# Expert results added to sums in memory by indirect DMA, instead of gathered for each token

### Which function is being tuned?

```python
x = x + 0.5 * ffn0(layernorm(x))              # ternary
x = x + attention0(layernorm(x))              # latent, 16 heads, 4 x 512 tokens
x = x + 0.5 * ffn0(layernorm(x))
x = x + 0.5 * experts(layernorm(x))           # <- the change
x = x + attention1(layernorm(x))              # 16 heads of 128
x = x + 0.5 * experts(layernorm(x))           # <- the change

def experts(x):                                # T = 2048, TOP_K = 8, E = 48 kept of 128, CAP = 96
    logits = where(old_to_new == -1, -inf, x @ gate_weight.T)
    top_v, top_i = top_k(softmax(logits), 8);  top_v = top_v / sum(top_v)
    flat_e, flat_w, tok = old_to_new[top_i].reshape(-1), top_v.reshape(-1), repeat(arange(T), 8)
    pos = place of the request in its expert's queue, in token order
    valid = pos < CAP                          # 16384 requests, only 48 * 96 = 4608 slots
    xb[flat_e, pos] = x[tok]
    g, u = split(xb @ gate_up_proj)            # 256 -> 2 x 96
    out = (silu(g) * u) @ down_proj            # 96 -> 256
    return zeros.at[tok].add(out[flat_e, pos] * flat_w * valid)
```

### Which lines change?

Each row that is dispatched is 308 words long instead of 256: the normalised token, 48 gate weights (scaled by 0.5 and by the inverse of the splitting scales) and the token's number. A blank slot has weights of 0 and the number of a spare row behind the 2048. The experts multiply each result row by the weight that came with it, half of the rows on ScalarE and half on VectorE, and GpSimd adds the 96 rows of one expert to one of two sums in memory (2144 x 256 each) with an accumulating indirect DMA; even experts go to one sum, odd ones to the other. Each of them waits for the one before it on the same sum. `combine` loads both sums with plain DMAs and adds them to x. The search for the weight of each slot on VectorE goes. There are two sets of slot rows and sums, one for each layer; the first is cleared in `prepare`, the second in 14 pieces between the transposes of the second attention. The row buffers of the experts are a ring of 5, loaded under a semaphore of their own, and the loops of `experts` are unrolled.

```diff
+ROW = D + E + 4
+ACCS = 2
+EC = 4
...
+def fill_blanks(eng, d, G, moe, filled, parts):
+
+
+    E_STEP = E // 4
+    for i in parts:
+        if i < 4:
+            rows = d["rows"][moe].rearrange("(e s) i -> s e i", s=CAP)[:, i * E_STEP:(i + 1) * E_STEP]
+            eng.dma_start(rows, G["blank_rows"][:, :, :]).then_inc(filled, 16)
+        else:
+            a, m = divmod(i - 4, ACCS)
+            to = d["sums"][moe][m]
+            if a < 4:
+                eng.dma_start(to[a * S:(a + 1) * S].rearrange("(p r) i -> p (r i)", p=P), G["blank_sums"][:, :]).then_inc(filled, 16)
+            else:
+                eng.dma_start(to[T:T + CAP], G["blank_sums"][0:CAP, 0:D]).then_inc(filled, 16)
+
+
+BLANKS = 4 + 5 * ACCS
...
+            sp.wait_ge(blank_made, 3)
+            fill_blanks(sp, d, G, 0, G["filled"], range(BLANKS))
...
                     for t in range(g * TPB, (g + 1) * TPB):
                         moved(pool, G["live"], scattered, due, t, t == 0, lambda at: pool.indirect_dma_start(
-                            out=d["scratch_a"], out_offset=bass.IndirectOffsetOnAxis(ap=G["slot"][:, at:at + 1], axis=0),
-                            in_=h[:, t * D:(t + 1) * D], in_offset=None, bounds_check=SLOTS - 1, oob_is_err=False))
+                            out=d["rows"][route - 1], out_offset=bass.IndirectOffsetOnAxis(ap=G["slot"][:, at:at + 1], axis=0),
+                            in_=h[:, t, :], in_offset=None, bounds_check=SLOTS - 1, oob_is_err=False))
 
                 for g in range(B):
                     pool.wait_ge(idx_ready, FREE + g + 1)
+                    pool.wait_ge(rows_ready, g + 1)
...
-                    ch.link(last)
-                    ch.link(dve.tensor_tensor(prob[:, :, :], prob[:, :, :], taken, ALU.mult))
-
-                    ch.link(dve.tensor_tensor(same[:, :, :, :], key[:, :, :].unsqueeze(2).to_broadcast([P, TPB, TOPK, E]),
-                                              keyt[:, :, :].unsqueeze(3).to_broadcast([P, TPB, TOPK, E]), ALU.is_equal))
-                    ch.link(dve.tensor_tensor(same[:, :, :, :], same[:, :, :, :],
-                                              prob[:, :, :].unsqueeze(2).to_broadcast([P, TPB, TOPK, E]), ALU.mult))
-                    ch.link(dve.tensor_reduce(G["slot_w"][:, dyn(g * TPB * TOPK, TPB * TOPK)], same[:, :, :, :].rearrange("p j k e -> p (j k) e"), X, ALU.add))
+                        last = dve.tensor_scalar(h[:, dyn(g * TPB + j, 1), D:D + E].rearrange("p a e -> p (a e)"), prob[:, j, :],
+                                                 den[:, j:j + 1], 0.5 / (W_SCALE * HID_SCALE), ALU.mult, ALU.mult)
+                    last.then_inc(rows_ready, 1)
...
-        xs = [sb(f"xs{i}", [CAP, EC, D], F32, c) for i in range(RING)]
+        xs = [sb(f"xs{i}", [CAP, EC, ROW], F32, c) for i in range(XRING)]
...
+        def weight_of(n, m):
+
+            at = D + n * EC + m
+            return xs[n % XRING][:, m, at:at + 1]
...
+            for n in range(NCH):
+                i = n % RING
+                if n >= RING:
+                    sp.wait_ge(w_lo, n - RING + 1)
+                for m in range(EC):
+                    sp.dma_start(gu[i][:, m], gu_d[n, :, m]).then_inc(loaded[i], 16)
+                sp.dma_start(dn[i][:, :, :], dn_d[n]).then_inc(loaded[i], 16)
+                if n >= XRING:
+                    for m in range(ACCS):
+                        sp.wait_ge(summed[m], 16 * (EC // ACCS) * (n - XRING + 1))
+                sp.dma_start(xs[n % XRING][:, :, :], xs_d[n]).then_inc(rows_in[n % XRING], 16)
...
+            down(NCH - 1)
+
+        def free_rows(eng, n):
+
+            if n >= RING:
+                for m in range(ACCS):
+                    eng.wait_ge(summed[m], 16 * (EC // ACCS) * (n - RING + 1))
...
-                n = it * RING + i
+            def out(n):
+                act.wait_ge(y_mm, n + 1)
+                free_rows(act, n)
+                for m in range(EC // 2):
+                    last = act.activation(ys[n % RING][:, m, :], y_ps[0:CAP, m, :], ACT.Copy, scale=weight_of(n, m))
+                last.then_inc(ys_act, 1)
...
-                    split_rows(*after(it, i))
-                n = it * RING + i
+            def out(n):
+                dve.wait_ge(y_mm, n + 1)
+                free_rows(dve, n)
+                for m in range(EC // 2, EC):
+                    last = dve.tensor_scalar(ys[n % RING][:, m, :], y_ps[0:CAP, m, :], weight_of(n, m), None, ALU.mult)
+                last.then_inc(ys_dve, 1)
...
+        @block.gpsimd
+        def _(pool):
+
+
+            for n in range(NCH):
+                for m in range(EC):
+                    e = n * EC + m
+                    if m == 0:
+                        pool.wait_ge(ys_act, n + 1)
+                    if m == EC // 2:
+                        pool.wait_ge(ys_dve, n + 1)
+                    acc = e % ACCS
+                    if e >= ACCS:
+                        pool.wait_ge(summed[acc], 16 * (e // ACCS))
+                    pool.indirect_dma_start(
+                        out=d["sums"][moe][acc],
+                        out_offset=bass.IndirectOffsetOnAxis(ap=xs[n % XRING][:, m, D + E:D + E + 1].bitcast(U32), axis=0),
+                        in_=ys[n % RING][:, m, :], in_offset=None, bounds_check=T + CAP - 1, oob_is_err=True,
+                        compute_op=ALU.add).then_inc(summed[acc], 16)
+            for acc in range(ACCS):
+                pool.wait_ge(summed[acc], 16 * E // ACCS)
...
+        def rows_of(flat, g):
+            return flat.rearrange("(t p) d -> p t d", p=P)[:, g * TPB:(g + 1) * TPB]
+
+        @block.sync
+        def _(sp):
+            for g in range(NG):
+                if weights:
+                    if g >= 2:
+                        sp.wait_ge(low, g - 1)
+                    sp.dma_start(view[g], src[g]).then_inc(raw_in[g], 16)
+                if g >= YR:
+                    sp.wait_ge(added, ACCS * (g - YR + 1))
+                for m in range(ACCS):
+                    sp.dma_start(y[g % YR][m][:, :].rearrange("p (t d) -> p t d", d=D),
+                                 rows_of(d["sums"][moe][m][0:T], g)).then_inc(loaded[g][m], 16)
+            if out is not None:
+                stored = s("stored")
+                for g in range(NG):
+                    sp.wait_ge(added, (g + 1) * ACCS)
+                    sp.dma_start(rows_of(out, g),
+                                 G["x"][:, g * TPB * D:(g + 1) * TPB * D].rearrange("p (t d) -> p t d", d=D)).then_inc(stored, 16)
+                sp.wait_ge(stored, 16 * NG)
 
...
+            for g in range(NG):
+                xg = G["x"][:, g * TPB * D:(g + 1) * TPB * D]
+                for m in range(ACCS):
+                    dve.wait_ge(loaded[g][m], 16)
+                    if m:
+                        dve.wait_ge(added, g * ACCS + m)
+                    dve.tensor_tensor(xg, xg, y[g % YR][m][:, :], ALU.add).then_inc(added, 1)
+                if weights:
+                    dve.wait_ge(high, g + 1)
+                    dve.scalar_tensor_tensor(parts[g][:, :, 1, :], view[g], W_SCALE, parts[g][:, :, 0, :],
+                                             ALU.mult, ALU.subtract).then_inc(low, 1)
...
-            if latent:
-                sp.wait_ge(zeros_out, 16 * ZEROS)
+                if not latent and g % 2 == 1 and g // 2 < BLANKS:
+                    fill_blanks(sp, d, G, 1, filled, (g // 2,))
+            sp.wait_ge(filled, 16 * BLANKS)
```

More of the change, by code:

```diff
@@ L763, in experts @@
         dn_d = d["downT"].rearrange("(n m) i o -> n i m o", m=EC)
[L764 to L788, removed]
+        xs_d = d["rows"][moe].rearrange("(n m s) i -> n s m i", m=EC, s=CAP)
+        LOADS = 16 * (EC + 1)
+        def weight_of(n, m):
+            at = D + n * EC + m
+            return xs[n % XRING][:, m, at:at + 1]
@@ L790, in _ @@
         @block.sync
         def _(sp):
[L792 to L805, removed]
@@ L809, in _, with turn @@
         @block.tensor
         def _(pe):
-            def turn(it, i):
-                pe.wait_ge(loaded[i], LOADS * (it + 1))
-                pe.wait_ge(xT_lo, FREE + it * RING + i)
+            def turn(n):
+                i = n % RING
+                pe.wait_ge(rows_in[n % XRING], 16 * (n // XRING + 1))
+                if n >= 1:
+                    pe.wait_ge(xT_lo, n)
                 for m in range(EC):
                     for k in range(KD):
-                        last = pe.transpose(t_ps[:, m, k * CAP:(k + 1) * CAP], xs[i][:, m, k * P:(k + 1) * P],
+                        last = pe.transpose(t_ps[:, m, k * CAP:(k + 1) * CAP], xs[n % XRING][:, m, k * P:(k + 1) * P],
@@ L843, in down @@
                 last.then_inc(y_mm, 1)
[L845 to L856, removed]
+            turn(0)
+            for n in range(NCH):
+                if n + 1 < NCH:
+                    turn(n + 1)
+                up(n)
+                if n >= 1:
+                    down(n - 1)
@@ L858, in _, with split_rows, split_up @@
```

(116 more changed lines are left out.)

194 lines of the change are left out of this document (65 added, 129 removed).

### What does the profiler show before the change?

The page is one execution under the profiler, slowest core; times in us unless marked ns, Lnnn a source line. Parts: engine busy times, 40 slices in busy tenths (PEclk is TensorE's granted clock), DMA queues, the critical chain, the costliest instruction groups (busy, mean ns, idle before and its releaser), DMA issues. The chain is left out here.

```text
span 1712.3 us, 29248 instructions
## 1 busy us (share of the span) xinstructions
PE 1140.0 (67%) x10124; PEld 796.6 (47%) x10132; DVE 1165.6 (68%) x2505; ACT 688.5 (40%) x1645; POOL 668.6 (39%) x895
## 2 busy tenths in 40 slices
PE   2746999999753057100699999999999985006700
PEld 1533566666442047100366666666666664006600
DVE  4456999999786556555477777777777755836633
ACT  0234666665321057401444445444554443006700
POOL 1033555555425600483233333333333332650065
PEclk9768999999965568655799999999999996558955
DMA  6002888686601199630144333343333430129832
GB/s 215 0 0 51 172 167 183 128 151 127 124 1 46 65 243 274 240 102 2 32 77 78 75 73 71 78 78 73 74 72 78 75 66 0 74 68 281 230 90 82
DMA packets 421352, 176.17 MB, mean 103 GB/s; under 512 B 351722, under 2 KB 415110, under 8 KB 420064
## 3 DMA queue, kind: packets, MB, share of 16 engines
q1 hardware_dynamic: 412384, 155.55, 40.1%
q0 software_dynamic: 8832, 18.91, 3.2%
HBM read 67.40 MB, written 28.31 MB: 56 GB/s over the span
## 5 line engine op out<-in xcount | busy, mean ns | idle before, releaser
L1427 POOL TENSOR_SCALAR p_hl_<-p_,rinv_ 128x512 f16<-128x512 f32 (+3 forms) x256 | 197.5, 771 | 22.0
L1427 POOL TENSOR_SCALAR p_hl<-p,rinv 128x512 f16<-128x512 f32 (+3 forms) x256 | 165.4, 646 | 22.0
L1305 ACT ACTIVATE p_<-s_ps_,nmax_ 128x512 f32<-128x512 f32 (+3 forms) x256 | 131.8, 526 | 103.7 <-DVE nmax_ L1347 103.6
L1305 ACT ACTIVATE p<-s_ps,nmax 128x512 f32<-128x512 f32 (+3 forms) x256 | 131.6, 526 | 102.8 <-DVE nmax L1347 102.8
L1360 DVE SCALAR_TENSOR_TENSOR p_hl_<-p_,rinv_s_,p_hl_ 128x512 f16<-128x512 f32 (+3 forms) x256 | 143.9, 563 | 38.0 <-POOL p_hl_ L1427 31.0
L1425 POOL TENSOR_SCALAR rinv_s_<-rinv_ 128x4 f32<-128x4 f32 x64 | 14.2, 222 | 345.3 <-DVE rinv_ L1352 340.2
L1212 PE MATMUL s_ps_<-kTh,qT_ 128*128 128x512 f16 (+3 forms) x768 | 132.8, 305 | 17.0 <-DVE kTh L1341 15.5
L1360 DVE SCALAR_TENSOR_TENSOR p_hl<-p,rinv_s,p_hl 128x512 f16<-128x512 f32 (+3 forms) x256 | 142.3, 613 | 1.7 <-POOL p_hl L1427 1.7
L1212 PE MATMUL s_ps<-kT,qT 128*128 128x512 f16 (+3 forms) x768 | 131.0, 300 | 8.4 <-ACT p L1305 8.4
L1347 DVE TENSOR_REDUCE nmax_<-s_ps_ 128x1 f32<-128x512 f32 (+3 forms) x256 | 108.4, 481 | 5.3 <-PE s_ps_ L1212 4.9
L1003 POOL DMA_INDIRECT y<-scratch_b,slot x44 | 58.4, 1328 | 122.2 <-DVE y L1029 109.1
(11 more groups left out here) (312 smaller groups left out, 2611.2 us busy)
## 6 DMA issues: line engine op xcount, KB each, us to landing
gu<-gupT SPq DMA_DIRECT2D x48, 192.0 KB, 4.8
gu_<-gupT SPq DMA_DIRECT2D x48, 192.0 KB, 4.5
scratch_a<-zero SPq DMA_DIRECT2D x3, 1536.0 KB, 6.1
dn<-downT SPq DMA_DIRECT2D x12, 384.0 KB, 6.2
xs<-scratch_a SPq DMA_DIRECT2D x12, 384.0 KB, 7.7
scratch_b<-ys SPq DMA_DIRECT2D x12, 384.0 KB, 3.9
dn_<-downT SPq DMA_DIRECT2D x12, 384.0 KB, 6.1
xs_<-scratch_a SPq DMA_DIRECT2D x12, 384.0 KB, 6.8
```

The source lines that it names most:

```text
L1305: act.activation(p[par][:, Q_AT[i]:Q_AT[i] + cols], s_ps[:, Q_AT[i]:Q_AT[i] + cols], ACT.Exp, bias=nmax[par][:, i:i + 1], accum_out=total[ ...
L1427: pool.tensor_scalar(split_part(n, i, 0), p[par][:, Q_AT[i]:Q_AT[i] + (i + 1) * P], rinv[par][:, i:i + 1], P_SCALE, ALU.mult, ALU.mult).th ...
```

### What were the times without the change?

| | before |
|---|---|
| median of 3 runs | 1716.56 us |
| profiled execution, its own time | 1714.07 us |
| its span | 1712.3 us |
| granted TensorE clock, mean | 0.829 |
| busy share PE / DVE / ACT / POOL | 67% / 68% / 40% / 39% |
| DMA packets, MB, mean rate | 421352, 176.17 MB, 103 GB/s |
| DMA share of 16 engines, hardware / software queue | 40.1% / 3.2% |

### Faster or slower?

Change in run time: +3.6%.

| | before | after |
|---|---|---|
| median | 1716.32 us (4 runs, 1712.66 to 1716.72) | 1777.69 us (4 runs, 1770.70 to 1781.35) |
| ratio to before | 1 | 1.0358, 95% interval 1.0322 to 1.0393 |
| span of the profiled execution | 1712.3 us | 1769.0 us |
| its own time | 1714.07 us | 1770.7 us |
| granted TensorE clock, mean | 0.829 | 0.832 |

The account below looks back on a forecast made before the run. Bound by DMA engines 85% busy in the second expert stage, then by gathers in the combine. Combines -74, expert stages +48, routing, clearing and fills +10: -16, so about 1700 us, range 1650 to 1780.

Parts of the forecast that it names:

- The gathers leave the path, and plain loads are cheap: Both combines: plain loads replace gathers; second takes some 36 us, 50 saved; first 60 us, 24 saved; together -74 us.
- A link costs 3.8 us, so a stage grows by 24: Expert stages: 24 scatter-adds in a row, 91 us; stage 119 instead of some 95 us, +48 for both.
- The early clearing costs 3 us: Before the layers' work, GpSimd clears the blanks early: +3 us.
- Routing costs 2 us a layer more: Routing must finish the gate weights before the first scatter: +2 us each.
- The clearing in the second attention costs 3 us: 10 MB of fills pass through the queue of the second attention's transposes: +3 us.
- The sentence on the other side: Expert stages: large transfers stretch a link to 5.5 us, another 82 us, end near 1782; chance of slower 0.37.

Follow-up runs that it names:

- a kernel that let them run ahead: Row buffers of the experts a ring of 11 instead of 5, against the changed kernel with the clearing moved into the first attention; 1764.53 us, 1.0291 times before.

### Why was the prediction wrong?

The forecast was 1700 us, 16 below before; the time measured was 1777.7 us, 61 above (56.7 in the profiled spans). The main cause is the chain of scatter-additions in the two expert stages: 24 links in a row at 5.3 us each, 127 us in which the results of a stage reach memory, where plain stores had let them out of PSUM within 65 us. The two stages grew from 100.7 and 96.2 us to 166.4 and 163.7 us, +133. The combines gave back 107, and the first block took another 35. The time lies just inside the upper end of the stated range, 1780, but on the slower side, which had been given a chance of 0.37.

- **The gathers leave the path, and plain loads are cheap.** Right, and more so than forecast: -107 us against -74. The combines took 43.5 us (60 expected) and 20.8 us (36 expected). With little else for the DMA engines to move, they reached 290 and 303 GB/s, where the sum had used the 237 GB/s of an expert stage, and at these rates the 12.6 and 6.3 MB fill the whole of both combines: the splits, the tail and the switch, 9 and 11 us in the sum, lay beside the transfers.

- **A link costs 3.8 us, so a stage grows by 24.** This is the step that failed. The mechanism was right: with four sums instead of two, at the same bytes added, the stages fell from 170 and 165 us to 136. The size was not. A link took 4.15 us on quiet queues: an instruction of 1.41 us on GpSimd, 1.9 us from its end to the landing, and 0.8 us until GpSimd starts the next one on the same sum; the instruction on the other sum fits in between. With overwriting instead of adding, a link was 3.19 us: 0.92, 1.4 and 0.85. So the 2.4 us of a plain scatter from issue to landing were about right, and the forecast left 1.4 us for the read of the destination, the hop back to GpSimd and busy queues together. The addition took 1.0 of them, half as a longer instruction and half on the way, and the hop 0.8, which is all of the 1.4 and more, with nothing yet for busy queues. Loads on the same DMA engines then stretch a link: in a kernel that let them run ahead it took 9.5 us beside 250 GB/s and 4.1 us beside 48 GB/s, and with most loads out of the way (weights loaded for three steps only, a row ring of 11) the 24 links took 108.5 us instead of 127. The mean of 5.3 us against 3.8 is 36 us a stage, 73 for both. First results 3 us later and a tail of 6 us a stage, which the sum left out, add some 19; the stages before had been taken 3.5 us too short each, which takes 7 off. Together these are the 85 us by which the two stages missed the forecast.

- **Only the chain was priced, not the engine that issues it.** 48 instructions of 1.53 us and gaps of 0.3 us are 88 us of GpSimd in a stage, more than the 65 us of before even if no addition waited for another. Four sums showed it: the phase of additions fell from 128 to 96 and 99 us, with instructions back to back, and not to 65. So about half of the growth of that phase, from 65 to some 127 us, went with the shorter chain. The other half is put down to the issuing, whose 88 us are most of what was left; no run here made the issuing cheaper without shortening a link as well.

- **The early clearing costs 3 us.** This step failed too: the first block took 34.7 us longer. The forecast charged GpSimd's work alone (its two new memsets took about 4 us) and nothing for the 14 stores. SyncE needed 34 us only to issue 14 stores, 10.1 MB, behind the loads, and the block does not end before SyncE is through. With these stores moved between the transposes of the first attention, where SyncE issues each in 0.58 us, the first block fell from 59.1 to 25.6 us; the attention, whose DMA engines were 78% busy, took 13.7 us of it back, and the kernel came to 1759.2 us. The block that ends with the issuing is shown by that; that full queues are what makes it slow was read from the 100% DMA share and not tested by itself.

- **Routing costs 2 us a layer more.** It gained 6.0 us over both. The forecast charged the later first scatter, and missed that three VectorE operations of 1.76 us for each of four groups go: in the traces the first layer's scatters took up to 2.2 us in places before and all but the first 1.0 us after. Which part of the 6.0 this explains was not tried.

- **The clearing in the second attention costs 3 us.** No cost shows: that block became 1.4 us shorter.

The sentence on the other side, a link of 5.5 us and an end near 1782, hit the outcome closely, but partly by luck. Its link was near the measured 5.3 us, but loads in flight, its reason, are only part of that: the link is 4.15 us without them and 4.5 us with most of them gone. The row that it leaned on, 2 MB of weights in 13.5 us, shows how long a large transfer takes itself and not what it does to a small one. And the 32 us missing for the first block and the 33 us too few for the combines cancelled.

No kernel here shows this design ahead of before. Of those that leave out no work, four sums with the clearing moved came nearest, at 1727.1 us. There is no measurement of four sums with a larger row ring, nor of the clearing in a place where neither a block's end nor a busy queue pays for it.

### What carries over to other kernels?

A chain of dependent indirect DMAs is priced by four numbers, all of them from a trace: the instruction on the issuing engine, the time from its end to the landing on quiet queues, what loads of that very stage add to it, and the hop from the landing to the next issue (here 1.4, 1.9, up to 5 and 0.8 us). The instructions alone, count times length with their gaps, are a floor that more accumulators don't lower. Compare that floor with what the stage needs today before moving work from an exposed stage into a busy one. A store that nobody waits for still has a price where it is issued: a block that ends on all engines ends after the last issue, and here 14 stores took 34 us to issue behind a block's loads with the DMA engines fully busy, but 0.58 us each between the transposes of an attention.

### What did the runs show of the hardware that was not expected?

**An accumulating indirect DMA occupies GpSimd longer, and takes longer on the way.** An instruction for 96 rows of 1 KB took 1.41 us against 0.92 us without the addition, and the DMA landed 1.9 to 2.0 us after the instruction's end against 1.4, on queues that carried nothing else. The Trainium skill, in "DMA: Bandwidth & Descriptors", section "Rules for kernel authors", says that an accumulate must wait for the earlier DMA's semaphore, as nothing holds the bytes between its read and its write. No run here left that wait out.

**Loads in flight can more than double the landing time of a small DMA.** In the kernel whose loads ran ahead, an addition landed 3.4 us after its issue on quiet queues and 8.2 us after it beside loads that kept the engines busy at 250 GB/s, with no longer instruction on GpSimd; a link took 4.1 and 9.4 to 9.6 us. The Trainium skill, in "DMA: Bandwidth & Descriptors", section "Queues, rings and completion order", says that a DMA engine takes its queues in turn, one whole packet of descriptors after another. The trace agrees in that loads and additions land interleaved: an addition issued at 1617.97 us landed at 1626.15, after a load issued 0.5 us behind it (1625.78) and before one issued 2.9 us ahead of it (1626.79). How many descriptors a turn has, no run here shows.

**A long VectorE operation with two inputs in SBUF lengthens GpSimd's indirect DMA instructions.** In the kernel before, most gathers of the first combine took 1.0 to 1.2 us, but four of them 4.0 to 4.9 us, each time while VectorE was in one of its four weight splits of 4.4 us (timeline, GpSimd, then VectorE):

```profile
713.08 4.07 POOL L1003 DMA_INDIRECT y<-scratch_b,slot  x1 [0.30 <-issue]
717.45 1.00 POOL L1003 DMA_INDIRECT y<-scratch_b,slot  x1 [0.30 <-issue]
718.75 4.89 POOL L1003 DMA_INDIRECT y<-scratch_b,slot  x1 [0.30 <-issue]
```

```profile
711.84 4.43 DVE L1033 SCALAR_TENSOR_TENSOR w_q<-raw,w_q 128x4096 f16<-128x4096 f32 x1 [2.37 <-ACT w_q L984]
718.35 4.42 DVE L1033 SCALAR_TENSOR_TENSOR w_k<-raw,w_k 128x4096 f16<-128x4096 f32 x1 [2.08 <-ACT w_k L984]
```

Those four took GpSimd 13 us longer than four others. Length alone is not the cause, nor is any VectorE work: in the routing of the same kernel, scatters beside a tensor_tensor of 1.76 us, which has two inputs in SBUF, took 1.5 us (2.2 once), and those beside the tensor_reduce of 1.75 us that follows, which has one, took 0.97 us, in each of the four groups (timeline, both engines):

```profile
551.61 1.76 DVE L723 TENSOR_TENSOR same<-same,prob 128x1536 f32<-128x1536 f32 x1
552.72 1.49 POOL L430 DMA_INDIRECT scratch_a<-h__,slot  x1 [0.30 <-issue]
553.49 1.75 DVE L725 TENSOR_REDUCE slot_w<-same 128x1536 f32 x1
554.51 0.97 POOL L430 DMA_INDIRECT scratch_a<-h__,slot  x1 [0.30 <-issue]
```

The additions do the same, 2.5 us instead of 1.41 beside a weight split of the experts. The Trainium skill, in "SBUF — State Buffer", section "Who interferes with whom", says that a VectorE instruction with two SBUF inputs contends with a GpSimd instruction that reads SBUF. The traces agree with that rule, as the indirect DMAs take their row numbers from SBUF. No run here changed one operation's inputs and nothing else.
